# A graph layer with eight experts: the rows of each expert sorted through memory, and only the two chosen experts computed

## The edit

The tiles are taken in order from the fewest edges to the most. Each finished tile is normalised and routed, and its rows are scattered to `z_rows` in memory twice, once for each chosen expert, behind the rows that this expert already has (`rank_rows` counts them with a triangular matrix). The tiles 0 to 23 of the new order form four groups. When a group is scattered, blocks of 128 rows of one expert (`SLOTS`: 23, 21, 19 and 13 blocks, enough in the worst case) are loaded, transposed, taken through that expert and stored to `e_rows`. The last tile isn't scattered: it goes through all 8 experts. At the end GpSimd fetches the two results of each row, and VectorE weighs and adds them.

A static plan spreads the work over turns. Each turn holds one piece of a tile's gathered sums (88 pieces) and, once a group is open, as a rule one expert step. The hidden rows now come out of TensorE as rows by hidden units (`up` with 512 columns) and are transposed before `down`; the biases are added by a product with a matrix that picks the expert. In the core of the diff, `hand_over` runs on SyncE (it copies a routed tile and its places), `scatter_rows` on GpSimd when a tile's list of indices ends, and `fetch_results` on GpSimd after the last gather; the loop with `sum_part` is TensorE's, the one with `match_rest` VectorE's.

```diff
-GT = 3
-ORDER = [24, 7, 23, 22, 0, 21, 20, 1, 19, 18, 2, 17, 16, 3, 15, 14, 4, 13, 12, 5, 11, 10, 6, 9, 8]
-PIECES = (4, 2, 2)
+ORDER = list(range(NT - 1, -1, -1))
+PARTS = [2] * 14 + [4] * 9 + [8, 16]
+GROUPS = [(0, 8), (8, 15), (15, 21), (21, 24)]
+SLOTS = [(2 * TN * (b - a) + X * (P - 1)) // P for a, b in GROUPS]
+SORTED = FIRST_SLOT[-1]
+STEPS_ALL = SORTED + X
+OPEN = [FIRST[10], FIRST[17], FIRST[23], FIRST[24] + 10, FINAL[24] + 2]
...
+            def hand_over(e):
+                if e:
+                    sp.wait_ge(sorted_in, 32 * e)
+                if e >= 2:
+                    sp.wait_ge(place_rdy, e - 1)
+                    sp.dma_start(xn_go[0:TN, :], xn[0:TN, (e - 2) % 3, :]).then_inc(go_rdy, 16)
...
+            def scatter_rows():
+                pool.reg_add(handed, handed, 16)
+                pool.wait_ge(go_rdy, pool.snap(handed, min_val=16, max_val=16 * EVENTS))
+                for c in range(2):
+                    pool.indirect_dma_start(out=z_rows, ...)
...
+            def fetch_results(i):
+                pool.wait_ge(ys_st[0], 16 * ((done + 1) // 2))
+                for c in range(2):
+                    pool.indirect_dma_start(out=cg[0:TN, i % 4, c, :], in_=e_rows[g], ...)
...
+            def up(s):
+                pe.matmul(into, sel[:, s % 3, 0:n], b1_p[:, :], start=True, stop=False)
+                for c in range(DC):
+                    last = split_mm(into, high[:, c, 0:n], low[:, c, 0:n],
+                                    flat(w1h[:, c, e, :]), flat(w1l[:, c, e, :]), False, c == DC - 1)
...
+            def down(s):
+                pe.matmul(into, sel[:, s % 3, 0:n], b2_p[:, :], start=True, stop=False)
+                for hc in range(HC):
+                    last = split_mm(into, hh[:, s % 2, hc, 0:n], hl[:, s % 2, hc, 0:n],
+                                    flat(w2h[:, hc, e, :]), flat(w2l[:, hc, e, :]), False, hc == HC - 1)
...
+            for k in range(TURNS):
+                if k < len(PIECES):
+                    sum_part(k)
+                for i in range(NT):
+                    if k == FINAL[i] + 1:
+                        turn_tile(i)
+                    if k == FINAL[i] + 2 and i < LAST:
+                        rank_rows(i)
...
+                for g, s in steps_at(k):
+                    for n in to_down(g, s):
+                        turn_hidden(n)
+                    for n in to_turn(g, s):
+                        turn_slot(n)
+                    for n in to_up(g, s):
+                        up(n)
+                    for n in to_down(g, s):
+                        down(n)
+                for i in range(NT):
+                    if k == FINAL[i] + 1:
+                        logits(i)
...
+            match_first(0)
+            for k in range(TURNS):
+                if k < len(PIECES):
+                    match_rest(k)
+                    if k + 1 < len(PIECES):
+                        match_first(k + 1)
...
+                    if k == FINAL[i] + 2 and i < LAST:
+                        place_rows(i)
...
+                    for n in to_down(g, s):
+                        low_of_hidden(n)
+                    for n in to_turn(g, s):
+                        low_of_slot(n)
...
+                for i in combined_at(k):
+                    sum_results(i)
+                for i in range(NT):
+                    if k == FINAL[i]:
+                        take_tile(i)
+                    if k == FINAL[i] + 1:
+                        choose(i)
```

More of the change, by code:

```diff
@@ new lines @@
+LAST = NT - 1
+PARTS = [2] * 14 + [4] * 9 + [8, 16]
+GROUPS = [(0, 8), (8, 15), (15, 21), (21, 24)]
+SLOTS = [(2 * TN * (b - a) + X * (P - 1)) // P for a, b in GROUPS]
+FIRST_SLOT = [sum(SLOTS[:g]) for g in range(len(GROUPS) + 1)]
+SORTED = FIRST_SLOT[-1]
+STEPS_ALL = SORTED + X
+STRIDE = [(TN * (b - a) + P - 1) // P * P + P for a, b in GROUPS]
+REGION = [X * s + X * P for s in STRIDE]
+BASE = [2 * P + sum(REGION[:g]) for g in range(len(GROUPS))]
+ROWS = 2 * P + sum(REGION)
+SMAX = max(SLOTS)
+CUT = 5
@@ new lines, with plan_steps @@
+EVENTS = NT + 1
+ECP = EC + QC * (max(PARTS) + RING + 1)
+PIECES = [(i, part) for i in range(NT) for part in range(PARTS[i])]
+FIRST = [sum(PARTS[:i]) for i in range(NT)]
+FINAL = [FIRST[i] + PARTS[i] - 1 for i in range(NT)]
+OPEN = [FIRST[10], FIRST[17], FIRST[23], FIRST[24] + 10, FINAL[24] + 2]
+DOUBLE = [FIRST[i] + p for i in (21, 22) for p in (0, 2)]
+def plan_steps():
+    steps, waiting = [], []
+    for g in range(len(GROUPS)):
+        waiting += [(g, s) for s in range(FIRST_SLOT[g] - 1, FIRST_SLOT[g + 1] + 1)]
+    waiting += [(len(GROUPS), s) for s in range(SORTED, STEPS_ALL + 1)]
+    k = 0
+    while waiting or k < len(PIECES):
+        now, room = [], 2 if k in DOUBLE else 1
+        while waiting and room > 0 and k >= OPEN[waiting[0][0]]:
+            g, s = waiting.pop(0)
+            now.append((g, s))
+            if s != FIRST_SLOT[g] - 1 and not (g < len(GROUPS) and s == FIRST_SLOT[g + 1]):
+                room -= 1
+            elif s == FIRST_SLOT[g] - 1:
+                break
+        steps.append(now)
+        k += 1
+    return steps
@@ new lines, with combined_at, group_of, is_last_of_group @@
+STEPS = plan_steps()
+TURNS = len(STEPS)
+SUMS_AT = len(PIECES) + 2
+LATE = GROUPS[-1][0]
+def combined_at(k):
+    if k >= TURNS:
+        return []
+    if SUMS_AT <= k < SUMS_AT + (LATE + 1) // 2:
+        a = 2 * (k - SUMS_AT)
+        return list(range(a, min(a + 2, LATE)))
+    return list(range(LATE, LAST)) if k == TURNS - 2 else []
+def group_of(i):
+    return next(g for g, (a, b) in enumerate(GROUPS) if a <= i < b)
+def is_last_of_group(i):
+    return any(i == b - 1 for _, b in GROUPS)
@@ L80, in build_program @@
+GROUPS_BEFORE = [sum(b <= i for _, b in GROUPS) for i in range(NT)]
+assert NT * TN == N and sorted(ORDER) == list(range(NT)) and ECP <= EB * P
+assert 2 * CUT < max(PARTS) and PARTS[LAST] > 2 * CUT and min(PARTS) >= 2
 def build_program(nc, x, src, dst, rel, norm, gnn_w, gamma, beta, wr, br, w1, b1, w2, b2,
@@ L228, in build_program @@
+        logit_mm = sem("logit_mm")
         dlt_rdy = sem("dlt_rdy")
         tnh_rdy = sem("tnh_rdy")
[L230 to L237, removed]
+        both_rdy = sem("both_rdy")
+        rank_mm = sem("rank_mm")
+        place_rdy = sem("place_rdy")
+        cnt_mm = sem("cnt_mm")
@@ new lines, in build_program @@
+        slots_rdy = sem("slots_rdy")
+        cnt_read = sem("cnt_read")
+        moved_rdy = sem("moved_rdy")
+        pick_mm = sem("pick_mm")
+        pick_rdy = sem("pick_rdy")
+        go_rdy = sem("go_rdy")
+        sorted_in = sem("sorted_in")
+        pad_st = sem("pad_st")
+        ld_xs = [sem(f"ld_xs{i}") for i in range(3)]
+        xs_t = sem("xs_t")
+        xh_rdy = sem("xh_rdy")
+        xl_rdy = sem("xl_rdy")
+        sel_rdy = sem("sel_rdy")
+        up_mm = sem("up_mm")
+        gelu_rdy = sem("gelu_rdy")
@@ new lines, in build_program @@
+        hid_t = sem("hid_t")
+        hh_rdy = sem("hh_rdy")
+        hl_rdy = sem("hl_rdy")
+        down_mm = sem("down_mm")
+        ys_rdy = sem("ys_rdy")
+        ys_st = [sem(f"ys_st{i}") for i in range(2)]
+        own_h = sem("own_h")
+        own_l = sem("own_l")
+        wfull_rdy = sem("wfull_rdy")
+        own_add = sem("own_add")
+        cg_in = [sem(f"cg_in_{i}") for i in range(4)]
+        ld_x1 = [sem(f"ld_x1_{i}") for i in range(4)]
+        drained = sem("drained")
+        x2_rdy = sem("x2_rdy")
@@ L358, in store_out @@
[L358 to L380, removed]
+            def load_xin(i):
+                if i >= 4:
+                    sp.wait_ge(xn_rdy, i - 3)
+                    sp.wait_ge(x1_st[i % 2], 16 * ((i - 4) // 2 + 1))
+                sp.dma_start(x1[0:TN, i % 4, :], x[nodes(i), :]).then_inc(ld_xin[i % 4], 16)
@@ L383, in _ @@
+            store_out(LAST)
+            for i in range(4):
+                sp.wait_ge(st_out[i], 16 * ((NT + 3 - i) // 4))
         @block.gpsimd
@@ L456, in _ @@
                 pool.wait_ge(land[j], turns * (16 * QC))
+            pool.sem_inc(drained, 1)
+            pool.wait_ge(moved_rdy, len(GROUPS))
+            pool.wait_ge(acc_done, NT)
+            for i in range(LAST):
+                fetch_results(i)
         @block.tensor
@@ L552, in sum_part @@
                               skip_group_check=True)
-                pe.reg_mov(left, part_of(pe, g, k, part, parts))
-                sum_batch(m_set)
-                with pe.If_ne(left, 1):
-                    with pe.Fori(1, pe.snap(left, min_val=2, max_val=NEVER)):
-                        sum_batch(2)
-            def t_free(g, i):
-                if not (isinstance(g, int) and g == 0 and i == 0):
-                    pe.wait_ge(t_read, use_of(g, i))
-            def turn_over(g, first, tiles):
-                pe.wait_ge(z_rdy, g + 1)
-                t_free(g, first // 2)
-                for k in range(first, min(first + 2, tiles)):
-                    for c in range(DC):
```

(101 more changed lines are left out.)

934 lines of the change are left out of this document (537 added, 397 removed).

## What the kernel has to compute

```python
# h = layernorm(x); W[r] is block-diagonal: 8 blocks of 32 x 32 for each of 8 relations
x = x + sum_over_edges(norm_e * h[src_e] @ W[rel_e])       # added up at node dst_e
xn = layernorm(x) * gamma + beta
logits = xn @ Wr + br                                      # 8 experts
top_vals, top_idx = top_k(logits, 2)
w_full = softmax(top_vals) at top_idx, 0 elsewhere
for e in range(8):
    hid = gelu(xn @ W1[e] + b1[e])                         # 256 -> 512
    x = x + w_full[:, e] * (hid @ W2[e] + b2[e])           # 512 -> 256
```

## Baseline

| | before |
|---|---|
| time, median of 3 runs | 1041.25 us (1037.77 to 1044.58) |
| the profiled execution: its own time | 1049.27 us |
| the profiled execution: its span | 1047.4 us |
| TensorE (PE) busy | 921.9 us, 88% |
| VectorE (DVE) busy | 588.5 us, 56% |
| GpSimd (POOL) busy | 505.0 us, 48% |
| ScalarE (ACT) busy | 343.7 us, 33% |
| DMA traffic | 106.93 MB |
| share of PE in the chain that ended last | 82% |

### Its profile

One profiled execution on the slowest core, in us unless ns is written; L12 is line 12 of the kernel. 1 busy time (PEld: TensorE's weight loads), 2 busy tenths in 40 slices (PEclk: granted clock), 3 DMA queues, 4 the chain that ended last, 5 costly groups with the idle time before them and its releaser, 6 DMA issues.

```text
span 1047.4 us, 21220 instructions
## 1 busy us (share of the span) xinstructions
PE 921.9 (88%) x5662; PEld 857.3 (82%) x5663; DVE 588.5 (56%) x1739; ACT 343.7 (33%) x682; POOL 505.0 (48%) x594
## 2 busy tenths in 40 slices
PE   0599526988787999999899999989999999998997
PEld 0488415977575999989899999989999989998997
DVE  5666664456443566447545755754576467455543
ACT  1255542222011333314232343333343334323443
POOL 1100076574777765675267347713743673385000
PEclk9999855989888999999999999999999999999999
DMA  9388573232333332232133223311321232132000
GB/s 233 127 350 346 213 257 93 74 100 77 103 93 100 98 104 72 82 96 86 51 88 103 59 65 95 101 48 43 102 75 57 77 97 81 42 89 74 16 1 15
DMA packets 51160, 106.93 MB, mean 102 GB/s; under 512 B 15990, under 2 KB 31029, under 8 KB 47925
## 3 DMA queue, kind: packets, MB, share of 16 engines
q0 software_dynamic: 22304, 60.85, 20.1%
q1 hardware_dynamic: 21276, 44.39, 11.9%
q10 hardware_dynamic: 7470, 0.32, 0.5%
HBM read 76.72 MB, written 28.80 MB: 101 GB/s over the span
## 4 chain that ended last, share of the span: by engine, by line
PE 82%; issue 6%; POOL 4%; DVE 4%; DMA 2%; SPq 1%; POOLq 1%; ACT 0%; DVEq 0%; ACTq 0%
PE bank L462 20%; PE bank L464 20%; PE bank L463 20%; PE bank L540 18%; POOL gath L441 3%; PE bank L597 1%; PE bank L581 1%; DMA gath<-y_rows,idx 1%; DMA xall<-in_x 1%; PE bank L477 1%; SPq L314 1%; SPq L309 1%; PE bank L572 1%; DVE rs L795 0%; PE bank L503 0%
## 5 line engine op out<-in xcount | busy, mean ns | idle before, releaser
L441 POOL DMA_INDIRECT gath<-y_rows,idx x464 | 471.5, 1016 | 168.0 <-issue 124.6
L745 ACT ACTIVATE hidden<-bank,b_s 128x376 f32<-128x376 f32 (+1 forms) x288 | 159.5, 554 | 533.8 <-PE bank L464 533.2
L540 PE MATMUL bank<-gath,m_s 128*125 x904 | 227.9, 404 | 60.5 <-POOLq L440 49.8
L540 PEld LDWEIGHTS bank<-gath,m_s 128*125 128x125 f32 x904 | 172.2, 198 | 92.9 <-issue 68.7
L462 PE MATMUL bank<-w2h,hh 128*125 128x256 f32 x800 | 230.5, 288 | 0.0
L463 PE MATMUL bank<-w2l,hh 128*125 128x256 f32 x800 | 225.7, 282 | 0.0
L464 PE MATMUL bank<-w2h,hl 128*125 128x256 f32 x800 | 225.6, 282 | 0.0
L1100 DVE TENSOR_TENSOR hl<-hidden,hh 128x376 fp32r<-128x376 f32 (+1 forms) x288 | 142.6, 520 | 113.2 <-ACT hh L747 106.6
L462 PE MATMUL bank<-xth,w1h 128*128 128x376 f32 (+1 forms) x576 | 206.0, 358 | 0.0
L464 PE MATMUL bank<-xth,w1l 128*128 128x376 f32 (+1 forms) x576 | 193.9, 337 | 0.0
L463 PE MATMUL bank<-xtl,w1h 128*128 128x376 f32 (+1 forms) x576 | 193.9, 337 | 0.0
(11 more groups left out here) (121 smaller groups left out, 583.4 us busy)
## 6 DMA issues: line engine op xcount, KB each, us to landing
y_rows<-ybuf SPq DMA_DIRECT2D x24, 1024.0 KB, 3.9
w_stage<-in_w SPq DMA_DIRECT2D x16, 512.0 KB, 7.5
gath<-y_rows,idx POOLq DMA_INDIRECT x464
xz<-in_x SPq DMA_DIRECT2D x25, 125.0 KB
out_x<-x SPq DMA_DIRECT2D x25, 125.0 KB
xall<-in_x SPq DMA_DIRECT2D x4, 768.0 KB, 10.9
y_rows<-ybuf SPq DMA_DIRECT2D x1, 384.0 KB
wraw<-in_gnn_w ACTq DMA_DIRECT2D x8, 32.0 KB, 7.4
```

The lines of the kernel that those rows point to most:

```text
L441: pool.indirect_dma_start(out=gath[:, s, :], out_offset=None, in_=y, in_offset=bass.IndirectOffsetOnAxis(ap=idx[:, s:s + 1], axis=0),).the ...
L540: pe.matmul(bank_acc[0:TN, 0:D], m_s[:, m_set * QC + j, :], gath[:, bass.ds(s * QC + j, 1), :].rearrange("p a d -> p (a d)"), start=False, ...
L745: act.activation(hidden[:, e % 2, hc, 0:cols], bank_of[:, 0:cols], ACT.Gelu, bias=b1_s[:, e, hc:hc + 1])
```

## A guess before measuring

The prediction took GpSimd's stream of gathers and scatters as the limit: 797 us to the end of gathering, 55 for stops, 91 for the tail and 2 more make 945 us, range 865 to 1,020.

## Timing with the edit

Run time went up by 2.5%.

The changed kernel takes 1067.91 us (median of 4 runs, 1065.32 to 1069.71) where the kernel before takes 1042.42 us beside it: a ratio of 1.0249, 95% interval 1.0207 to 1.0291. It is 2.5% slower; 945 us were forecast.

A forecast was written before the change was run, and what follows sets the result against it.

The forecast's parts named there:

- 84 expert steps at 4.8 us: On TensorE: 76 sorted blocks and 8 steps for the last tile, 405 us where 557 stood.
- A batch of four gathers: On GpSimd: a batch with its index copy takes 5.1 us when nothing holds it; 116 batches make 592 us.
- The slower outcome that was named: Gathers and expert steps wait for one another in 64 turns: 205 us on 888, near 1,093; chance of slower 0.12.
- The first gather: At the start of GpSimd's gathering: it was to stay at 139 us, as in the kernel before.
- that fewer expert steps free TensorE, and that GpSimd's stream is then the limit: Across the kernel: expert steps fall from 557 to 405 us of TensorE, which alone frees it; GpSimd becomes the limit.
- The term of the stops: On GpSimd: 55 us, an estimate, for waits for routing, light tiles of few batches and ring slots held by expert steps.
- the forecast's own floor for the gathers: On GpSimd: first gather at 139 us, batches 592 and scatters 66, so gathering can't end before 797 us.
- The term of the tail: After the last sum: about 19 turns at 4.8 us, 91 us, with the 48 fetches of results running beside them.

## Afterwards

### Why the prediction was wrong

**The main cause.** Computing two experts in place of eight took 111 us of work off TensorE (921.9 us busy before, 810.8 after, although its sums of gathered rows rose from 227.9 to 279.0 us at a lower granted clock). But the sorting gave TensorE 130 us more of idle time, 72 of them before the first expert step, and that is why the kernel ended 2.5% slower, at 1067.9 us. Three costs of the sorting lie behind it, each priced by a run without it. With tiles handed to GpSimd without waiting for their routing the kernel took 1036.7 us; without fetching and adding the results of 21 tiles at the end, 1041.0; with expert steps that need not wait for a whole group, 1024.8; with the first two together, 1008.9; with all three, 945.0 us, 9.2% below the kernel before. Each alone is worth at least about the 25 us that were lost. Together they are worth 123 us, more than the 101 of the three by themselves: TensorE's idle time after 126 us fell from 211 to 129 us, and as many products took it 688 us in place of 729, at a higher granted clock (0.905 over the run in place of 0.852). These runs leave out work as well as waits (the sorted rows, 42 fetches with their loads and stores, look-ups), so they bound what a better order could gain; that the last of them meets the forecast of 945 us is chance.

**What was right.** 84 expert steps at 4.8 us: a step took 4.9 us on TensorE. A batch of four gathers took 5.1 us on GpSimd, before and after. The slower outcome that was named, gathers and expert steps waiting for one another in each turn (1093 us), was the right direction, and it was given 12 chances in 100; but more than half of the new idle time lies ahead of the turns that it spoke of. The first gather came at 130 us where 139 was taken over from the chain of the kernel before. On GpSimd's timeline there, 139 is the second gather; the first began at 130 us too, and was a long one that the kernel after didn't have:

```profile
129.56 8.74 POOL L441 DMA_INDIRECT gath<-y_rows,idx  x1 [1.67 <-issue]
```

**The step that failed: that fewer expert steps free TensorE, and that GpSimd's stream is then the limit.** The sum set all expert steps before the last sum under the gathers and priced only a tail. It left out that the first expert step has to wait until a group of eight tiles is gathered, normalised, routed and scattered. In the kernel after it began at 390 us. Up to there TensorE was idle for 135 of 264 us, at a granted clock of 0.63; from there to the last sum at 934 us it was busy for 494 of 544 us. In that stretch a turn that was read out took 8.2 us: 1.9 for the sums of one batch, 0.5 for routing, 5.2 for the step and 0.6 until the next sum, more than the 5.1 us of a batch. Two runs price it there. With the products of the first expert matrix done twice, some 91 us of added work lengthened the stretch by 55; with 9 of its 65 steps moved ahead it was 34 us shorter, 3.8 us each. TensorE is the main limit in it, not free. What taking products away would give at an unchanged clock isn't shown: with most of them left out the granted clock fell from 0.94 to 0.72, and the stretch stayed as long. The 16 steps that the second run put into the stretch before cost 15 us where 78 us of work went in, so the idle time there was real room.

**The term of the stops: 55 us were allowed, 156 came.** With a first gather at 130 us the forecast's own floor for the gathers is 797 less 9, 788 us; they ended at 944. GpSimd's waits in the kernel after (us in total, times, longest) name most of it:

```profile
POOL z_rows L607 <- DMA xn_go<-xn: 81.7, 17, 7.2
POOL gath L640 <- DMA gath<-y_rows,idx: 22.4, 16, 4.4
POOL idx L616 <- PE bank L763: 21.7, 8, 8.9
```

These are waits for handed-over tiles, for gathers to land and for TensorE to read the ring of row buffers. They aren't all worth their length: with tiles handed over without waiting, the hand-over waits fell from 81.7 to 22.1 us, those for landing rose from 22.4 to 58.5, and the kernel gained 31 us. How much of the stops is owed to the slower sums ahead of a tile's routing, at a clock of 0.63, isn't shown.

**The term of the tail: 91 us forecast, 132 measured.** The 19 steps left took 4.4 to 4.6 us each only where nothing else was to be done. In the turns that also add up two finished tiles they took 5 to 8 us and more: a buffer's load waits for the store before it, VectorE waits for the load (34.0 us in all), and TensorE's next product waits for VectorE (19.7 us). Without this work the tail was 105 us, and 12 of the 27 us saved are the same steps at a granted clock of 0.94 in place of 0.82. The tail began at 934 us, 10 ahead of the end of the gathers: the last three batches are gathered and never summed.

**What the trace of before could have told.** The sum should have been drawn on an axis of time. Ten light tiles, each with three batches (15.3 us) and two scatters (3 us), leave no expert step before about 320 us; with a stop of 5 us a tile, which only the kernel after shows (46.1 us in nine), before about 370. Behind that stand 65 turns with a step of 4.8 us, sums of 1.3 batches (116 batches in 88 pieces) at 1.8 us each and some routing, 0.5, both read from the kernel after: 7.6 us, 494 us in all, and then the tail of 91. That is an estimate, made afterwards, of 955 us without one more wait, no far cry from the 945 that were forecast; what was measured lies 20 us higher at the first step (390), 50 in the second stretch, for as long as TensorE was idle there, and 41 in the tail: 1066 us, the span. So an axis of time would have shown which waits had no slack to hide in, and the range should have reached higher.

### What to carry to other kernels

When work is taken off the engine that bounds a kernel, add up its idle time stretch by stretch as well as its work: a sort by key brings a stretch in which nothing can be computed yet, and one at the end in which results are put back. In an order of "gather a group, then compute it", the first group's size sets the start and an even mix of work per turn is lost; one price per engine over the whole run doesn't see it. A run that takes work away from TensorE isn't a clean test of whether TensorE is the limit if the granted clock falls with it; adding work, or moving it, kept the clock here (0.97 and 0.94, where it was 0.94) and gave a slope.

### What the runs showed of the hardware

With most of an expert step's products taken out, the kernel was as slow as with them (1064.7 against 1067.9 us). The granted clock of that stretch fell from 0.94 to 0.72, and the same sums of gathered rows took 256 us in place of 169; TensorE was also idle for 150 of the 550 us, so the clock is one reason and not the only one. In the stretch that only gathers the clock was 0.63, and TensorE was idle for half of it. Eight records of such a sum took 3.77 us there, in a few us at a granted clock of 0.50, and 1.99 us later at 1.00 (566.73 us):

```profile
385.37 3.77 PE L763 MATMUL bank<-gath,m_s 128*125 x8 [1.21 <-POOLq L639]
```

The Trainium skill, in "TensorE: Matmul & The Clock Gate" (What's actually happening), has the clock at 1.2 or 2.4 GHz, set by how busy the engine was; the trace agrees, with a factor of 1.9 between the two durations.

Taking a wait of GpSimd away showed another behind it: an indirect gather keeps GpSimd for 0.95 us, but its rows land later, and the waits for landing that the kernel puts between batches grew from 4.4 to 24.3 us before the first expert step when most of the stops at hand-overs were gone. The Trainium skill, in "Perfetto Trace Analysis" (DMA Instruction — SWDGE (GPSIMD)), says that the interval shown for such an instruction ends when its descriptors are made and not when the data has moved; the waits for landing here agree.
